# First attention of a decoder kernel: shifted fp32r scores with keys on partitions in place of fp32 scores and transposed probabilities

## The chip, the cores and the metric

The kernel runs on one core of a Trainium2 chip. The metric is the device time of one launch in microseconds: 2348.76, the median of three runs (2346.62 to 2349.13). The names used below: TensorE (PE) multiplies matrices into PSUM, PEld is its loading of the stationary operand, VectorE (DVE) and ScalarE (ACT) work on SBUF and PSUM, GpSimd (POOL) on SBUF, and SyncE (SP) issues DMAs.

## The reference

The program is a decoder of two layers over x with 8 batches of 128 tokens and 512 channels. The change touches only the first step of the first layer, an attention of 32 heads of 16 channels whose output is added to x and then normalized:

```python
q, k, v = (proj(w_q), proj(w_k), proj(w_v))
scores = jnp.einsum('bhqd,bhkd->bhqk', q, k) / jnp.sqrt(jnp.float32(D_K))
attn = jax.nn.softmax(scores, axis=-1)
out = jnp.einsum('bhqk,bhkd->bhqd', attn, v)
out = out.transpose(0, 2, 1, 3).reshape(B, S, HIDDEN)
return jnp.einsum('bse,oe->bso', out, w_o)
```

After it come a linear attention over a context, a LoRA layer, a state-space mixer (the longest stage), a second attention and a routed layer. They are the same before and after.

## The kernel before, in words

`attention0` works on four pairs of batches. All engines run their own instruction lists in order, and semaphores tie them together. An order written out by hand decides what each engine does next; three pairs run in a loop, the fourth stands behind it.

At the start SP loads the first inputs, four weights of 512x512 and the residual. Every weight is split into a high part in fp32r (ScalarE, L400, 128x2048) and a low remainder (VectorE, L414); a product of two split operands is three fp32r matmuls per block of 128 channels (`split_products`, L214 to 224). The inputs are transposed and split in the same way (L356, L419).

`project` makes keys and queries with channels on the partitions (two halves each, 24 matmuls of 256 columns a half) and values with tokens on the partitions (two batches, 12 matmuls of 512 columns each). ScalarE evacuates: keys to `kT` (L367), queries to `qz` (L373, in two parts with zeros between), values to `va` with a column of ones behind each head (L378). VectorE makes four masked copies of the keys in `km` (L432).

`attend` runs 16 units of four heads for each pair. A unit is one fp32 matmul of 512 columns for the scores (L531; two records), the maximum of each row (L455), the subtraction (L457), the exponential (L390), four transposes of the probabilities by TensorE (L491), their evacuation to `probsT` (L387) and four fp32 value products of 17 columns (L547; eight records), whose last column is the sum of the probabilities. After four units VectorE takes the reciprocal of 16 sums (L442) and multiplies (L443). TensorE starts unit i's scores, then the transposes of unit i-2, then the value products of unit i-3. At a pair's end the next inputs enter and are projected, then the attention output is transposed, split (L356, L419), multiplied with the output weight and added to the residual (L473); statistics for the norm follow (`norm.gather`, L194).

Two pairs of PSUM banks hold scores and evacuations; each use waits for the bank's last reader through a `Ring`.

Of the kernel before, what the change touches and what calls it, by code (L numbers as in the profile page):

```python
# [4 lines left out]
F32 = mybir.dt.float32  # L5
# [8 lines left out]
P = 128  # L14
# [257 lines left out]

def attention0(nc, c, t, res, norm, x, w_attn, later):
# [4 lines left out]

    with ExitStack() as s:
# [3 lines left out]
        def sem(name):  # L283
            return c.enter_context(nc.semaphore("a_" + name))

        banks = [s.enter_context(nc.psum_tensor(f"a_bank{i}", [P, D], F32)) for i in range(8)]
# [4 lines left out]
        raw = [sb(f"raw{i}", [P, KT, D]) for i in range(len(ORDER))]  # L291
        xin = sb("xin", [P, 2, D])
# [3 lines left out]
        qz, kT = sb("qz", [P, 2, KT, 2 * P]), sb("kT", [P, KT, 2 * P])  # L296
        km = sb("km", [P, 4, KT, 2 * P])
        va = sb("va", [P, 2, H0, DK0 + 1])
        shifted, probs, probsT = sb("shifted", [P, 2, D]), sb("probs", [P, 2, D]), sb("probsT", [P, 2, D])
        peak = sb("peak", [P, 2, 4])  # L300
        rden = sb("rden", [P, H0 // 2])
        attn = sb("attn", [P, 2, D])

        NU = 16
        w_in = [sem(f"w_in{i}") for i in range(len(ORDER))]
        w_hi, w_lo, set_up = sem("w_hi"), sem("w_lo"), sem("set_up")
        x_in, res_in = sem("x_in"), sem("res_in")
        x_hi, attn_hi, km_ready = sem("x_hi"), sem("attn_hi"), sem("km")
        probs_ready, pv_done, chain = sem("probs"), sem("pv"), sem("chain")
        pair = lambda *names: [(n, j) for n in names for j in range(2)]  # L310

        ring_s = Ring(banks[0:2], sem("s_filled"), sem("s_freed"), list(range(NU)) + pair("x"), pair("x"))
        ring_o = Ring(banks[2:4], pv_done, sem("o_freed"), range(4))
        ring_a = Ring(banks[4:6], sem("a_filled"), sem("a_freed"), list(range(NU)) + pair("k", "q", "v"),
                      pair("k", "q", "v"))
        ring_v = Ring(banks[6:8], sem("v_filled"), sem("v_freed"), pair("attn", "out"))
        LINKS = NU + 4

        def run(eng, enter, project, attend):

            with eng.Fori(0, PAIRS - 1) as it:
                attend(it, lambda: enter(it, it + 1), lambda: project(it, it + 1))
            attend(PAIRS - 1, lambda: None, lambda: None)

        with nc.Block() as block:

            @block.sync
            def _(sp):
                sp.dma_start(xin[:, :, :], x[0:2, :, :].rearrange("b t d -> t b d")).then_inc(x_in, 16)
# [4 lines left out]

                def load(n):
                    sp.dma_start(xin[:, :, :], x[at(n * 2, 2), :, :].rearrange("b t d -> t b d")).then_inc(x_in, 16)

                ring_s.wait_taken(sp, None, ("x", 1))
                load(1)
                with sp.Fori(0, PAIRS - 2) as it:  # L340
                    ring_s.wait_taken(sp, it, ("x", 1))
                    load(it + 2)
# [3 lines left out]
            @block.gpsimd  # L346
            def _(pool):
                nc.gpsimd.memset(qz[:, :, :, :], 0.0).then_inc(set_up, 1)
                nc.gpsimd.memset(va[:, :, :, DK0:], 1.0).then_inc(set_up, 1)

            @block.scalar
            def _(act):
                act.sem_inc(ring_a.freed, 2)

                def high(dst, bank, j, done):
                    nc.scalar.activation(dst[:, :, j * P:(j + 1) * P], bank[:, :].rearrange("p (k n) -> p k n", k=KT),  # L356
                                         ACT.Copy).then_inc(done, 1)

                def enter(it, n):
                    for j in range(2):  # L360
                        high(xh, ring_s.to_read(act, it, ("x", j)), j, x_hi)

                def project(it, n):

                    for half in range(2):
                        bank = ring_a.to_read(act, it, ("k", half))
                        nc.scalar.activation(kT[:, 2 * half:2 * half + 2, :].rearrange("p k n -> p (k n)"),  # L367
                                             bank[:, :], ACT.Copy).then_inc(ring_a.freed, 1)
                    for half in range(2):
                        bank = ring_a.to_read(act, it, ("q", half))  # L370
                        for r in range(2):
                            rows = slice(64 * r, 64 * r + 64)
                            ins = nc.scalar.activation(  # L373
                                qz[rows, r, 2 * half:2 * half + 2, :].rearrange("p k n -> p (k n)"), bank[rows, :], ACT.Copy)
                        ins.then_inc(ring_a.freed, 1)
# [5 lines left out]
                def attend(it, enter_next, project_next):  # L381
                    for i in range(NU + 2):
# [5 lines left out]
                        if i < NU:  # L388
                            ring_s.wait_taken(act, it, i)
                            nc.scalar.activation(probs[:, i % 2], shifted[:, i % 2], ACT.Exp, scale=DK0 ** -0.5)\  # L390
                                .then_inc(probs_ready, 1)
# [1901 lines left out]
```

## Time and profile before

| | us |
|---|---|
| median of three runs | 2348.76 |
| the profiled execution's own time | 2350.0 |
| span in its profile, first to last instruction | 2348.3 |
| busy: PE | 2218.0 (94% of the span) |
| busy: PEld | 1786.1 (76%) |
| busy: DVE | 1599.1 (68%) |
| busy: ACT | 1188.1 (51%) |
| busy: POOL | 880.2 (37%) |

The busy times are of the whole execution, of which the first attention is the beginning; the shares of other stages hide it, so that stage has to be read in views that take a stretch of time. The profile's durations of a matmul include the time in which the next one already runs: the distance of two starts tells how long one holds TensorE. The mean granted TensorE clock over the execution is 0.972 of 2.4 GHz.

### The profile page before, as it was taken

What the parts mean: (1) busy time and instruction counts of PE and PEld (TensorE: products, weight loads), DVE (VectorE), ACT (ScalarE), POOL (GpSimd) and SP (SyncE); (2) the same over time, 40 slices, a digit from 0 to 9 for tenths busy, and PEclk for the clock granted to TensorE, in tenths of its full rate; (3) what the DMA queues carried; (4) which work ended last, traced back from release to release, by engine and by line L of the source; (5) the groups of instructions that cost most, each with busy time, mean ns of one, the idle gap of its engine ahead of it and who ended that gap; (6) DMA issues with size and microseconds to landing.
All of it is one profiled execution on the core that took longest, in us unless ns stands there. A gap on an engine that the chain in (4) does not pass through costs nothing. (4 is left out here: it accounts for less than half of the span.)

```text
span 2348.3 us, 40167 instructions
## 1 busy us (share of the span) xinstructions
PE 2218.0 (94%) x12992; PEld 1786.1 (76%) x12992; DVE 1599.1 (68%) x2358; ACT 1188.1 (51%) x1703; POOL 880.2 (37%) x583
## 2 busy tenths in 40 slices
PE   7999877999999999999999999999997799999987
PEld 6777666778878878878878877878876678777766
DVE  5445666886686686687687687687685665656567
ACT  4444423574574574574474475475473255545541
POOL 0000012484484484485385385385284100000001
PEclk9999888999999999999999999999998899999988
DMA  3000011111011011011011011011010200010000
GB/s 126 9 18 0 20 39 64 51 55 37 28 55 37 28 55 37 28 55 37 28 55 37 27 53 39 19 53 39 15 52 1 94 1 10 0 40 0 1 1 37
DMA packets 39422, 80.96 MB, mean 34 GB/s; under 512 B 8713, under 2 KB 10377, under 8 KB 39369
## 3 DMA queue, kind: packets, MB, share of 16 engines
q1 hardware_dynamic: 39288, 80.01, 10.1%
q8 instruction: 31, 0.51, 0.1%
q0 software_dynamic: 80, 0.26, 0.0%
q14 instruction: 23, 0.18, 0.0%
HBM read 77.37 MB, written 2.88 MB: 34 GB/s over the span
## 5 line engine op out<-in xcount | busy, mean ns | idle before, releaser
L1308 DVE SCALAR_TENSOR_TENSOR m_conv<-m_x,m_par,m_conv 128x508 f32<-128x508 f32 (+2 forms) x384 | 283.7, 739 | 26.0 <-ACT m_conv L1176 3.9
L1394 DVE TENSOR_TENSOR m_decay<-m_decay,m_cb 128x1024 f32<-128x1024 f32 x128 | 226.3, 1768 | 69.7 <-ACT m_decay L1252 69.7
L1149 POOL TENSOR_TENSOR m_yg<-m_yg,m_gate 128x512 f32 (+1 forms) x128 | 220.5, 1723 | 127.8 <-DVE m_yg L1413 86.0
L222 PE MATMUL m_x<-m_x_high,m_wih 128*128 128x512 f32 x512 | 221.0, 432 | 4.4 <-DVE m_conv L1308 4.4
L1422 DVE TENSOR_TENSOR m_ygl<-m_yg,m_ygh 128x512 fp32r<-128x512 f32 x128 | 88.9, 695 | 180.7 <-ACT m_ygh L1169 179.9
L1252 ACT ACTIVATE m_decay<-m_decay 128x1024 f32<-128x1024 f32 x128 | 135.9, 1062 | 144.6 <-DVE m_decay L1403 139.1
L1122 POOL TENSOR_TENSOR m_wil<-m_raw_in,m_wih 128x1024 fp32r<-128x1024 f32 x64 | 206.6, 3228 | 0.0
L222 PE MATMUL m_y<-m_woh,m_ygh 128*128 128x512 f32 x512 | 202.7, 396 | 2.0 <-DVE m_ygl L1422 1.4
L1169 ACT ACTIVATE m_ygh<-m_yg 128x512 fp32r<-128x512 f32 x128 | 80.5, 629 | 241.8 <-PE m_y L222 233.1
L222 PE MATMUL m_x<-m_x_high,m_wil 128*128 128x512 f32 x512 | 201.6, 394 | 0.0
L222 PE MATMUL m_x<-m_x_low,m_wih 128*128 128x512 f32 x512 | 200.2, 391 | 0.0
L222 PE MATMUL m_y<-m_wol,m_ygh 128*128 128x512 f32 x512 | 200.1, 391 | 0.0
L222 PE MATMUL m_y<-m_woh,m_ygl 128*128 128x512 f32 x512 | 200.1, 391 | 0.0
L222 PE MATMUL m_g<-m_x_high,m_wih 128*128 128x512 f32 x512 | 199.2, 389 | 0.0
L222 PE MATMUL m_g<-m_x_low,m_wih 128*128 128x512 f32 x512 | 199.2, 389 | 0.0
L222 PE MATMUL m_g<-m_x_high,m_wil 128*128 128x512 f32 x512 | 199.1, 389 | 0.0
L1155 POOL TENSOR_TENSOR m_squares<-m_squares,m_gate 128x512 f32<-128x512 f32 x128 | 166.1, 1298 | 10.0
L1403 DVE TENSOR_SCALAR m_decay<-m_d 128x1024 f32<-128x1024 f32 x128 | 155.6, 1216 | 5.6 <-DVE m_cb L1320 5.6
L1954 PE MATMUL c_bank<-c_km,c_qz 128*128 128x512 f32 x256 | 140.4, 632 | 2.7 <-DVE c_work L1852 2.5
L1152 POOL TENSOR_TENSOR m_gate<-m_yg 128x512 f32 (+1 forms) x128 | 133.4, 1042 | 18.9 <-POOL m_yg L1149 7.3
L791 POOL TENSOR_TENSOR res<-f_xs,f_bias 128x512 f32 (+1 forms) x8 | 12.7, 1586 | 337.6 <-DVE f_xs L210 337.6
L1122 POOL TENSOR_TENSOR m_ygl<-m_raw_bc,m_ygh 128x512 fp32r<-128x512 f32 x16 | 20.2, 1284 | 317.0 <-ACT m_ygh L1169 317.0
(369 smaller groups left out, 5396.2 us busy)
## 6 DMA issues: line engine op xcount, KB each, us to landing
m_raw_in<-in_w_chunks SPq DMA_DIRECT2D x64, 512.0 KB, 3.3
m_raw_out<-in_w_out SPq DMA_DIRECT2D x64, 256.0 KB, 3.5
a_raw<-in_w_attn SPq DMA_DIRECT2D x4, 1024.0 KB, 9.5
m_raw_bc<-in_w_bc SPq DMA_DIRECT2D x8, 512.0 KB, 4.5
a_xin<-in_x SPq DMA_DIRECT2D x4, 512.0 KB, 3.5
res<-in_x SPq DMA_DIRECT2D x1, 2048.0 KB, 17.5
l_cin<-in_ctx SPq DMA_DIRECT2D x8, 256.0 KB, 2.6
m_diff_s<-cs_parts SPq DMA_DIRECT2D x128, 6.0 KB
```

Source lines behind the costliest of these rows:

```text
L222: ins = nc.tensor.matmul(out, a, b, start=first and k == 0 and m == 0, stop=last and k == n - 1 and m == 2)
L1122: nc.gpsimd.tensor_tensor(dst, src, high_part.bitcast(F32), ALU.subtract).then_inc(done, 1)
L1149: nc.gpsimd.tensor_tensor(y, y, gate[:, i, half], ALU.mult).then_inc(gated, 1)
L1152: nc.gpsimd.tensor_tensor(gate[:, i, half], y, y, ALU.mult).then_inc(squared, 1)
L1155: nc.gpsimd.tensor_tensor(sums, sums, gate[:, i, half], ALU.add).then_inc(summed, 1)
L1169: nc.scalar.activation(dst, src, ACT.Copy, scale=scale).then_inc(done, 1)
L1252: nc.scalar.activation(decay[:, half], decay[:, half], ACT.Exp).then_inc(decayed, 1)
L1308: ins = nc.vector.scalar_tensor_tensor(out=acc[:, :, d:], in0=bank[:, :, :P - d], scalar=taps(TAPS - 1 - d), in1=acc[:, :, d:], op0=ALU.mu ...
L1394: nc.vector.tensor_tensor(decay[:, half], decay[:, half], cb[:, 4 * half:4 * half + 4, :].rearrange("p b l -> p (b l)").unsqueeze(1) .to_b ...
L1403: nc.vector.tensor_scalar(decay[:, half].rearrange("p h n -> p (h n)"), bank[:, :], 0.0, None, ALU.min).then_inc(ring_d.freed, 1)
L1422: nc.vector.tensor_tensor(ygl[m][:, :, :], yg[:, 4 * m:4 * m + 4, b * P:(b + 1) * P], ygh[m][:, :, :].bitcast(F32), ALU.subtract).then_inc ...
L1954: nc.tensor.matmul(bank[:, :].rearrange("p (h k) -> p h k", h=M1), qz[:, r, e, j * P:(j + 1) * P], km[:, :, e, j * P:(j + 1) * P], start=T ...
```

## The change

The scores are computed twice. A new class `Octets` runs 8 octets for each pair; an octet is eight heads of one batch.

- The projected keys and queries of a half are staged as a high and a low fp32r part (`stage`: ScalarE, then VectorE). Packing matmuls with 0/1 selections (`pe_pack`, two of 512 columns for each of 4 groups and of 4 halves) put a head's channels on 24 of 32 partitions, in three roles. ScalarE and VectorE copy the packed queries to `qp` and the packed keys to `kp`, the keys twice (x = 0, 1), each time masked by a column of scales and biases, so that `kp` also holds ones in a row of its own.
- First pass (`pe_scores`): four fp32r matmuls of 256 columns with queries on the partitions. VectorE takes the negated maxima of 128x1024 (`dve_peaks`), splits them into a high and a low part of 8 values each in `z`, TensorE transposes `z` to 16 rows (`pe_turn`), ScalarE copies these (`act_take`) and SP writes them with four small DMAs into spare rows of `qp` (`sp_shift`), beside the ones in `kp`.
- Second pass (`pe_shifted`): eight fp32r matmuls of 128 columns with keys on the partitions give scores that are already shifted. ScalarE's exponential of 128x1024 writes them to `pt` (`act_exp`). The transposes of probabilities and their evacuations go away, and so does the subtraction.
- The value products (`pe_values`) are eight fp32 matmuls of 128 columns with 64 stationary columns, values and ones, that write to the lower or upper half of the PSUM partitions. Their output has the channels on the partitions, so the transposes of the attention output go away. For each bank, which holds two octets, ScalarE copies the sums to `den` in four instructions (`act_dens`), VectorE takes a reciprocal of 128x256 and multiplies in four instructions (`dve_divide`), and GpSimd splits the result (`pool_split`, two operations of 128x256).
- The order: the loops over pairs are written out. TensorE works three octets ahead with the first pass, two ahead with the transpose. The output product and the residual addition of a pair move into the next pair's first two octets (`outward`, `add`). PSUM is now one double bank for the first pass, two double banks that serve transposes, shifted scores and the projections, and two for outputs. `kp` lies on the memory of the raw weights, so its first and second half wait for the splits of two and of four weights. The input tile is shared with the next stage's context tile, whose loads wait for the last transposes of the inputs. Zero and selection tiles are set up by GpSimd at the start (`prepare`). The stage's semaphores are cleared at its end, with a barrier.

```diff
-                            nc.tensor.matmul(bank[:, :].rearrange("p (h k) -> p h k", h=4),
-                                             qz[:, r, e, j * P:(j + 1) * P], km[:, :, e, j * P:(j + 1) * P],
-                                             start=True, stop=True).then_inc(ring_s.filled, 1)
...
+class Octets:
...
+        self.stage = [[sb(f"stage{i}{x}", [P, 2, 2 * P], F32R) for x in "hl"] for i in range(2)]
+        self.qp = sb("qp", [P, KT, 4, 2 * P], F32R)
+        self.va = sb("va", [P, self.groups * 96])
+        self.z, self.peak = [sb(f"z{i}", [P, 16], F32R) for i in range(2)], sb("peak", [P, 2, 8])
+        self.tc = [sb(f"tc{i}", [16, P]) for i in range(2)]
+        self.pt = [sb(f"pt{i}", [P, 8, P]) for i in range(2)]
+        self.den = sb("den", [P, 2, P])
...
+    def pe_pack(self, pe, it, name, part, kp):
+
+        nc, which = self.nc, 0 if name == "q" else 2
+        self.freed(pe, it, (name, part))
+        hi, lo = self.stage[part]
+        for c in range(4):
+            bank = self.to_fill(pe, it, ("p" + name, part, c))
+            nc.tensor.matmul(bank, self.sel[:, which, c], hi[:, :, :].rearrange("p e n -> p (e n)"), start=True, stop=False)
+            nc.tensor.matmul(bank, self.sel[:, which + 1, c], lo[:, :, :].rearrange("p e n -> p (e n)"),
+                             start=False, stop=True).then_inc(self.filled, 1)
+
+    def act_packs(self, act, it, name, part, kp):
...
+                for x in range(2):
+                    ins = nc.scalar.activation(kp[:, es, c, x, :], bank, ACT.Identity, scale=self.column[:, x:x + 1],
+                                               bias=self.column[:, 2 + x:3 + x])
...
+    def pe_scores(self, pe, g, kp):
+
+        it, n = divmod(g, self.n_oct)
+        if n:
+            pe.wait_ge(self.peaked, g)
+        for rows, e, c, toks, at0 in self.products(n):
+            ins = self.nc.tensor.matmul(self.bank_s[:, at0:at0 + 2 * P].rearrange("p (x k) -> p x k", x=2),
+                                        self.qp[rows, e, c, toks], kp[rows, e, c, :, toks], start=True, stop=True)
+        ins.then_inc(self.scored, 1)
+
+    def pe_turn(self, pe, g, ident):
+        pe.wait_ge(self.shift_lo, g + 1)
...
+        self.nc.tensor.transpose(self.bank_t[g % 2][0:16, 0:P], self.z[g % 2][:, :].bitcast(F32), ident[:, :])\
+            .then_inc(self.turned, 1)
+
+    def pe_shifted(self, pe, g, kp):
+
+        it, n = divmod(g, self.n_oct)
+        pe.wait_ge(self.shift_in[g % 2], 16 * self.shift_dmas * (g // 2 + 1))
+        pe.wait_ge(self.taken, min(g + 3, (it + 1) * self.n_oct))
+        for rows, e, c, toks, at0 in self.products(n):
+            for x in range(2):
+                ins = self.nc.tensor.matmul(self.bank_t[g % 2][:, at0 + x * P:at0 + (x + 1) * P], kp[rows, e, c, x, toks],
+                                            self.qp[rows, e, c, toks], start=True, stop=True)
+        ins.then_inc(self.scored_t, 1)
+
+    def pe_values(self, pe, g):
...
+            elif q >= 2:
+                pe.wait_ge(self.divided, 4 * it + q - 1)
...
+            ins = self.nc.tensor.matmul(self.bank_o[q % 2][64 * side:64 * side + 64, at0:at0 + P],
+                                        self.va[:, v_at:v_at + 64], self.pt[g % 2][:, h],
+                                        start=r == 0 and side not in begun, stop=True, skip_group_check=True)
...
+    def dve_peaks(self, dve, g):
...
+        nc.vector.tensor_reduce(peak, self.bank_s[:, :].rearrange("p (h k) -> p h k", h=8), axis=AX.X, op=ALU.max,
+                                negate=True).then_inc(self.peaked, 1)
...
+        nc.vector.tensor_copy(hi, src).then_inc(self.shift_hi, 1)
+        dve.wait_ge(self.shift_hi, g + 1)
+        nc.vector.tensor_tensor(lo, src, hi.bitcast(F32), ALU.subtract).then_inc(self.shift_lo, 1)
...
+    def sp_shift(self, sp, g):
...
+        for i, c in enumerate(cs):
+            sp.dma_start(self.qp[step * 3 // 4::step, e, c, j * P:(j + 1) * P].bitcast(F32),
+                         self.tc[g % 2][width * i:width * (i + 1), :]).then_inc(self.shift_in[g % 2], 16)
+
+    def act_exp(self, act, g):
+        act.wait_ge(self.scored_t, g + 1)
...
+        self.nc.scalar.activation(self.pt[g % 2][:, :, :].rearrange("p h n -> p (h n)"), self.bank_t[g % 2][:, :], ACT.Exp,
+                                  scale=self.dk ** -0.5).then_inc(self.exped, 1)
...
+    def act_dens(self, act, it, q):
+        act.wait_ge(self.pv, it * self.n_oct + (q + 1) * self.per_bank)
+        if it or q:
+            act.wait_ge(self.divided, 4 * it + q)
+        for rows, _, dens in self.halves(q):
+            ins = self.nc.scalar.activation(self.den[rows, :, :], dens, ACT.Copy)
+        ins.then_inc(self.dens, 1)
+
+    def dve_divide(self, dve, it, q):
+        nc, k = self.nc, 4 * it + q
+        dve.wait_ge(self.dens, k + 1)
+        nc.vector.reciprocal(self.den[:, :, :], self.den[:, :, :]).then_inc(self.inverted, 1)
...
+        for rows, values, _ in self.halves(q):
+            ins = nc.vector.tensor_tensor(self.attn[q % 2][rows, :, :], values, self.den[rows, :, :], ALU.mult)
+        ins.then_inc(self.divided, 1)
```

ScalarE's order in the projection of a pair:

```diff
+                def project(it):
+                    if it == 0:
+                        weight(0)
+                    stage(it, "k", 0)
+                    stage(it, "k", 1)
+                    if it == 0:
+                        weight(1)
+                        act.wait_ge(columns_made, 4)
+                        act.wait_ge(w_lo, 2)
+                    core.act_packs(act, it, "k", 0, kp)
+                    stage(it, "q", 0)
+                    if it == 0:
+                        weight(2)
+                        weight(3)
+                        act.wait_ge(w_lo, 4)
+                        act.wait_ge(core.selected, core.n_prepared())
+                    core.act_packs(act, it, "k", 1, kp)
+                    stage(it, "q", 1)
```

VectorE's order over the octets of a pair:

```diff
+                for it in range(PAIRS):
+                    project(it)
+                    for s in range(-3, NO + 3):
+                        if s + 3 < NO:
+                            core.dve_peaks(dve, it * NO + s + 3)
+                        if s < -1 and it:
+                            add(it - 1, s + 3)
...
+                        if core.ends_bank(s - 3):
+                            core.dve_divide(dve, it, (s - 3) // core.per_bank)
+                        if s == NO - 2 and it < PAIRS - 1:
+                            low(it + 1)
```

TensorE's order, behind the projection and a fill of three first passes, two transposes and, from the second pair on, the output products of the pair before:

```diff
+                    for s in range(NO + 1):
+                        if s + 2 < NO:
+                            core.pe_turn(pe, first + s + 2, t["ident"])
+                        if s + 3 < NO:
+                            core.pe_scores(pe, first + s + 3, kp)
+                        if s < NO:
+                            core.pe_shifted(pe, first + s, kp)
+                        if s:
+                            core.pe_values(pe, first + s - 1)
+                        if s == NO - 2 and it < PAIRS - 1:
+                            enter(it + 1)
```

## Rows read from the trace of the kernel before

**Rows 1.** Windows: stretch, length, busy PE, PEld, DVE, ACT, POOL; clock, DMA share, GB/s
```profile
41.70:68.60 26.90, 26.90 (x176) 20.57 (x175) 18.96 (x31) 15.16 (x26) 0.00 (x0) 1.00 0.00 1
```

**Rows 2.** Timeline of DVE: start us, us, line, operation, idle before
```profile
36.56 0.69 DVE L455 TENSOR_REDUCE a_peak<-a_bank 128x4 f32<-128x512 f32 x1 [9.75 <-PE a_bank L531]
...
98.30 0.69 DVE L455 TENSOR_REDUCE a_peak<-a_bank 128x4 f32<-128x512 f32 x1
...
267.67 1.28 DVE L194 BATCH_NORM_STATS2 norm_stats<-res 128x6 f32<-128x512 f32 x2
```

**Rows 3.** Timeline of the start, ACT, DVE and PE
```profile
13.10 1.91 ACT L400 ACTIVATE a_wh_q<-a_raw 128x2048 fp32r<-128x2048 f32 x1 [0.80 <-DMA a_raw<-in_w_attn]
...
15.04 2.29 DVE L414 TENSOR_TENSOR a_wl_q<-a_raw,a_wh_q 128x2048 fp32r<-128x2048 f32 x1 [0.42 <-ACT a_wh_q L400]
...
23.44 0.60 ACT L367 ACTIVATE a_kT<-a_bank 128x512 f32<-128x512 f32 x1 [2.43 <-PE a_bank L222]
...
35.40 1.12 PE L531 MATMUL a_bank<-a_km,a_qz 128*128 128x512 f32 x2 [0.77 <-ACT a_va L378]
```

**Rows 4.** Timeline of PE, consecutive fp32r matmuls of 256 and 128 columns
```profile
24.20 0.28 PE L222 MATMUL a_bank<-a_xh,a_wl_q 128*128 128x256 f32 x1
24.32 0.28 PE L222 MATMUL a_bank<-a_xh,a_wh_q 128*128 128x256 f32 x1
...
340.34 0.27 PE L222 MATMUL f_h<-f_xh,f_al 128*128 128x128 f32 x1
340.45 0.27 PE L222 MATMUL f_h<-f_xh,f_ah 128*128 128x128 f32 x1
```

**Rows 5.** Timeline of PE around matmuls on column halves
```profile
516.53 0.39 PE L222 MATMUL m_g<-m_x_low,m_wih 128*128 128x512 f32 x1
516.75 0.39 PE L222 MATMUL m_g<-m_x_high,m_wil 128*128 128x512 f32 x1
517.07 1.97 PE L1580 MATMUL m_y<-m_decay,m_xdt 128*64 128x128 f32 x32
518.97 0.39 PE L1554 MATMUL m_d<-m_diff_l,m_diff_s 27*128 27x512 bf16 x2
```

**Rows 6.** Groups of DVE by form: count, busy us, mean ns, idle
```profile
L1403 DVE TENSOR_SCALAR m_decay<-m_d 128x1024 f32<-128x1024 f32 x128 | 155.6, 1216 | 5.6 <-DVE m_cb L1320 5.6
...
L171 DVE TENSOR_TENSOR m_n<-m_n 128x8 f32<-128x8 f32 x24 | 4.0, 167 | 0.8
...
L442 DVE RECIPROCAL a_rden<-a_bank 128x16 f32<-128x16 f32 x16 | 4.0, 250 | 4.2 <-PE a_bank L547 4.2
...
L1836 DVE RECIPROCAL c_rden<-c_bank 128x32 f32<-128x32 f32 x16 | 5.6, 350 | 4.3 <-PE c_bank L1970 4.3
...
L443 DVE TENSOR_TENSOR a_attn<-a_bank,a_rden 128x256 f32<-128x256 f32 x16 | 6.8, 424 | 0.6
```

**Rows 7.** Groups of ACT by form
```profile
L1252 ACT ACTIVATE m_decay<-m_decay 128x1024 f32<-128x1024 f32 x128 | 135.9, 1062 | 144.6 <-DVE m_decay L1403 139.1
...
L806 ACT ACTIVATE f_hh<-f_h 128x128 fp32r<-128x128 f32 x8 | 2.2, 278 | 35.3 <-PE f_h L222 35.3
```

**Rows 8.** Timeline of SP's queue, two small DMAs
```profile
440.85 0.31 SPq L1067 DMA_DIRECT2D m_diff_s<-cs_parts  x1
441.27 0.24 SPq L1070 DMA_DIRECT2D m_diff_l<-cs_parts  x1
```

**Rows 9.** DMA view: issues, KB each, median us to landing
```profile
cs_parts<-m_yg SPq DMA_DIRECT2D x3, 256.0 KB, 2.0
...
mix_amp<-in_amp SPq DMA_DIRECT2D x1, 0.5 KB, 6.9
```

**Rows 10.** Groups of POOL by form
```profile
L1122 POOL TENSOR_TENSOR m_ygl<-m_raw_bc,m_ygh 128x512 fp32r<-128x512 f32 x16 | 20.2, 1284 | 317.0 <-ACT m_ygh L1169 317.0
```

**Rows 11.** Windows view, two stretches of the next stages
```profile
285.00:290.00 5.00, 3.37 (x29) 2.90 (x28) 4.62 (x13) 3.32 (x8) 0.00 (x0) 1.00 0.27 91
...
315.00:320.00 5.00, 1.11 (x4) 0.71 (x4) 3.35 (x13) 1.91 (x3) 1.61 (x1) 0.50 0.00 0
```

More of the change, by code:

```diff
@@ L283, in sem, with psum @@
         def sem(name):
-            return c.enter_context(nc.semaphore("a_" + name))
-        banks = [s.enter_context(nc.psum_tensor(f"a_bank{i}", [P, D], F32)) for i in range(8)]
+            own.append(nc.alloc_semaphore("a_" + name))
+            return own[-1]
+        def psum(name, width):
+            return s.enter_context(nc.psum_tensor("a_" + name, [P, width], F32))
         ORDER = "kqvo"
@@ L290, in attention0 @@
         wl = {n: sb(f"wl_{n}", [P, KT, D], F32R) for n in ORDER}
[L291 to L292 removed]
+        xin = later.tile
         xh, xl = sb("xh", [P, KT, 2 * P], F32R), sb("xl", [P, KT, 2 * P], F32R)
         oh, ol = sb("oh", [P, KT, 2 * P], F32R), sb("ol", [P, KT, 2 * P], F32R)
[L296 to L298 removed]
@@ L299, in attention0 @@
[L299 to L304, printed above, removed]
+        with ExitStack() as early:
+            raw = [early.enter_context(nc.sbuf_tensor(f"a_raw{i}", [P, KT, D], F32)) for i in range(4)]
+        kp = sb("kp", [P, KT, 4, 2, 2 * P], F32R)
+        core = Octets(nc, s, sem, "a", LAYOUT0, psum("s", 2 * D), [psum(f"t{i}", 2 * D) for i in range(2)],
+                      [psum(f"o{i}", D) for i in range(2)])
@@ L305, in attention0 @@
+        NO = core.n_oct
         w_in = [sem(f"w_in{i}") for i in range(len(ORDER))]
-        w_hi, w_lo, set_up = sem("w_hi"), sem("w_lo"), sem("set_up")
+        w_hi, w_lo, columns_made = sem("w_hi"), sem("w_lo"), sem("columns")
         x_in, res_in = sem("x_in"), sem("res_in")
-        x_hi, attn_hi, km_ready = sem("x_hi"), sem("attn_hi"), sem("km")
-        probs_ready, pv_done, chain = sem("probs"), sem("pv"), sem("chain")
-        pair = lambda *names: [(n, j) for n in names for j in range(2)]
@@ L312, in attention0 @@
[L312 to L323, printed above, removed]
+        x_filled, x_hi, x_lo = sem("x_filled"), sem("x_hi"), sem("x_lo")
@@ new lines, in stage, with values @@
+                def stage(it, name, part):
+                    bank = core.to_read(act, it, (name, part))
+                    nc.scalar.activation(core.stage[part][0][:, :, :].rearrange("p e n -> p (e n)"), bank, ACT.Copy)\
+                        .then_inc(core.stage_hi, 1)
+                def values(it, j):
+                    if it:
+                        act.wait_ge(core.pv, it * NO)
+                    bank = core.to_read(act, it, ("v", j))
+                    for beta in range(2):
+                        ins = nc.scalar.activation(core.value_target(j, beta), core.value_source(bank, beta), ACT.Copy)
+                    ins.then_inc(core.freed_a, 1)
@@ L486, in _ @@
+                for j in range(2):
+                    add(PAIRS - 1, j)
+                for j in range(2):
+                    dve.wait_ge(core.added, 2 * PAIRS - 1 + j)
+                    norm.gather(dve, 2 * PAIRS - 2 + j)
             @block.tensor
             def _(pe):
-                def transposes(src, ring, it, use):
-                    bank = ring.to_fill(pe, it, use)
-                    for k in range(KT):
-                        ins = nc.tensor.transpose(bank[:, k * P:(k + 1) * P], src[:, k * P:(k + 1) * P], t["ident"][:, :])
-                    ins.then_inc(ring.filled, 1)
@@ L567 @@
+                pe.wait_ge(w_lo, 4)
+                for j in range(2):
+                    outward(PAIRS - 1, j)
+    nc.clear_and_free_semaphores(own)
+    nc.all_engine_barrier()
 class Contexts:
```

514 lines of the change are left out of this document (341 added, 173 removed).

## The prediction

> **What bounds the kernel now.** Only the first stage changes, so I read that stage and carry the difference. First the table of windows over one pair's attention: TensorE is busy 26.90 of 26.90 us at granted clock 1.00, VectorE 18.96, ScalarE 15.16 [rows 1]. TensorE bounds this loop. Then VectorE's timeline for the pair's period: the first maximum of pair 0 starts at 36.56, of pair 1 at 98.30, so a pair takes 61.74 us, and the stage's last work, two row statistics, ends at 267.67 + 1.28 = 268.95 [rows 2]. Then the timeline of the start: the second half of the keys is evacuated at 23.44 and the first scores start at 35.40 [rows 3]. The chain of waits names lines of the last stage alone and is of no use here. All that follows the stage keeps its work, so the sum is the stage's new end minus 268.95.
>
> **TensorE's part per octet** (8 heads of one batch, replacing two of the old units). Full-clock fp32r matmuls of 256 columns start 0.12 apart, of 128 columns 0.11 (a run of twelve gives 0.107) [rows 4]. Scores: 4 x 0.12 = 0.48; one transpose 0.11; shifted scores: 8 x 0.107 = 0.86. The value products have the form of the later stage's matmuls on column halves, 128 rows by 64 columns: sixteen of them (32 records) start at 517.07 and the next work starts at 518.97, 1.90 in all [rows 5]. Sixteen at the 0.107 of a 128-column step are 1.71, so about 0.19 is lost at the exit, and the entry comes 0.32 after the last 512-column matmul where 0.22 is usual, 0.10 lost. Eight per octet: 0.86 + 0.29 = 1.15. Sum 2.60 an octet.
> The Trainium skill, "TensorEngine Tiling (Array Packing)", Key Properties, says that changing the tiling mode drains TensorE, and the change switches twice per octet. By that rule the drain falls on every octet; the trace's 0.29 is its price here, and without it an octet would be 2.31.
>
> **The loop's chain.** Four steps depend on each other: turn and scores of the next octet (0.11 + 0.48 and a tail of 0.16, since a 256-column matmul lasts 0.28), then VectorE's maximum over 128x1024, then two small operations, then the next turn. 128x1024 takes 1.22, an eight-element operation 0.17, with the hop 0.20 [rows 6]. So 0.75 + 1.22 + 0.40 + 0.08 for hops = 2.45. TensorE's own order gives more: turn, ScalarE's copy of it (128 columns, 0.28 [rows 7]; shifted waits for it, behind it values and the next turn), shifted 0.86, values 1.15: 0.62 + 0.86 + 1.15 = 2.63. I take 2.6 per octet; two old units take 4.3 (176 records at 14 a unit in 26.90 [rows 1]). ScalarE has 0.28 + 1.06 for the exponential [rows 7] and is hidden.
>
> **The shift's DMAs**, four an octet in SP's queue: issues start 0.42 apart [rows 8], the nearest landings are 2.0 for 256 KB and 6.9 for 0.5 KB [rows 9]. 4 x 0.42 + 2.0 + 0.28 = 4.0 or, at the far end, 8.9. The cover is two octets less the take, 4.9. I take the short landing, since the first row is an idle queue's: hidden.
>
> **The tail of a pair.** The divides of four banks come after the eighth maximum, each waiting for four ScalarE copies of denominators, and those for the divide before, as there is one buffer. Copies: 128x256 between the 0.28 of 128 and 1.06 of 1024 is 0.39, four in a row 1.45. Reciprocal over 128x256: 16 elements took 0.25, 32 took 0.35 [rows 6], 100 ns per 16, which gives 1.75. Bounds: 0.42 like an elementwise 128x256, 2.8 in proportion to the 32-element row. I take 1.75, nearest to the slope. Four multiplies of 0.42, overlapping: 1.45. Divide 3.2, bank 4.65.
> Let X be the end of the eighth maximum. Divide 0 to X+3.2; copies behind exponential 5 to 5.7; divide 1 to 8.95; next inputs' low parts to 10.25; value products 6 and 7 wait for divide 1 and end at 10.75. New keys start at X+10.8 and run 48 x 0.12 to 16.6. Divide 2 ends at 13.75, divide 3 at 18.4; only then VectorE splits the staged keys (0.7): the packing matmuls wait until X+19.1, a stall of 2.5.
> From there TensorE has 32 packing matmuls of 512 columns at 0.227 (spacing 0.22 to 0.23 [rows 5]), 7.3, all new, the queries 5.8 and values 5.4, and about 0.8 of waits for evacuations: X+38.4. Then the pipeline fills: three rounds of scores and maximum, the output products of the pair before (2 x 2.7) in the first two: 9.05. Five octets 13.0. Next X: 38.4 + 9.05 + 13.0 = **60.45 after this X**, against 61.74. Gain 1.3 a pair, 4 in three.
>
> **The start of pair 0.** Now ScalarE issues the staging of both key halves before the next weight's split. Keys' second half ends at 23.4 [rows 3]; staging to 24.0; weight copy 1.91 to 26.0; VectorE's split 2.29 [rows 3] to 28.3; packing copies (kp lies over the raw weights, so it waits) to 29.8; queries' first half, 24 matmuls, at half clock, since TensorE idled 4.5: to 34.9; staging, two weight copies, VectorE's two splits to 42.1; copies to 43.6; second half at half clock again to 48.7; values, packing, values, packing 2.7 + 1.8 + 2.7 + 1.8 with 0.4 of waits less overlap: **57.3** for the first scores, against 35.4. The half clock rests on a stretch of the next stages: busy 1.11 of 5 us, clock 0.50; busy 3.37 of 5, clock 1.00 [rows 11]. At half clock 24 such matmuls cost about 2.2 more.
> Fill without output products 7.4, five octets 13.0, and 2.5 for a half clock after a fill in which TensorE has little to do: X = 80.2.
>
> **The end.** Fourth X: 80.2 + 3 x 60.45 = 261.55. Divide 3 at X+18.3; GpSimd splits it, two operations of 128x256 at half of the 1.28 that 128x512 takes [rows 10]: 19.6; last output product 2.7, addition 0.7, statistics 0.6: 23.6; half clock after the idle 2.4: 26.0. End 287.6, with about 1.0 for clearing semaphores and a barrier 288.6. The other waits (setup by GpSimd, some 13 us before 23 us; input loads; six statistics in 0.7 gaps of the last pair) have cover; if the setup's were gone it would push the packing one for one.
> 288.6 - 268.95 = +19.6. On the profiled execution's 2350.0 that is 2369.6; the median of the three runs is 1.2 lower, so **2368**.
>
> **Rivals.**
> 1. Not slower: the chain of denominators and divides is short. If a bank's chain falls under about 2.9 (the reciprocal at 0.42, with copies beside it), values 6 and 7 wait for exponentials alone, the keys start at X+9.6, packing at 15.4 without a stall: 3.7 less in each of three pairs, and 8 less at the end: 19, giving **2349**, or 2340 when the clock also stays up (9.3 of the sum is half clock: 2.2 + 2.2 + 2.5 + 2.4). For it: an elementwise 128x256 takes 0.42. Against: both reciprocal rows. From 4.65 down to 2.9 the gain grows evenly.
> 2. The shift DMAs decide the loop: the round trip D gives an octet (D + 0.3)/2. With D = 8.9 it is 4.6, 2.0 more on five octets of four pairs, and two more at the tail: **2416**; at D = 6 it is 3.15, **2380**. For it: the 6.9 row. Against: the 2.0 row.
> 3. The loop runs at half clock, 1.2 GHz, as TensorE waits within each octet: matmul steps nearly double, 2.6 becomes 4.7, 2.1 on 7 octets of four pairs: **2427**. Against: 3.37 busy of 5 at clock 1.00 [rows 11], and the loop is fuller than that.
>
> **How the numbers follow.** Forecast 0.55 (own range 2357 to 2382: reciprocal at either end shifts it by -11 or +13), rival 1 0.25, rival 2 0.12, rival 3 0.08. What a measurement of this kernel can tell from no change is about 0.2%, 4.7 us. Rival 1 with the clock kept is faster, 0.15; without it the same, 0.10; all else is slower, 0.75. The range takes rival 1 nearly whole and most of rival 2: 2340 to 2392.
>
> **What would show it.** Right: first scores near 57; reciprocals of 128x256 near 1.75; octets 2.6 apart by the maxima; first maxima of pairs about 60 apart; a wait of TensorE for staged keys at each pair's start; stage end near 288. Wrong: reciprocals under 1 us, pairs less than 57 apart, or an octet's takes waiting for the shift DMAs.

## The result, and the profile after

The changed kernel takes 2394.78 us (median of four runs, 2394.27 to 2396.95) against 2348.2 for the kernel before beside it: a ratio of 1.0201, 95% interval 1.0183 to 1.0219. It is slower, as forecast, but by 46.6 us where 19.6 were forecast, and the time lies outside the range. The profiled execution took 2394.27 us, its span is 2392.4; before it was 2350.0.

VectorE's timeline after (start, duration, line, operation, and in brackets the wait before it) holds the start of the first two pairs, the eighth maximum of pair 0 and the stage's last work, which answer to [rows 2]:

```profile
56.33 1.21 DVE L533 TENSOR_REDUCE a_peak<-a_s 128x8 f32<-128x1024 f32 x1
...
78.15 1.23 DVE L533 TENSOR_REDUCE a_peak<-a_s 128x8 f32<-128x1024 f32 x1 [1.12 <-PE a_s L486]
...
121.94 1.22 DVE L533 TENSOR_REDUCE a_peak<-a_s 128x8 f32<-128x1024 f32 x1
...
309.14 1.27 DVE L194 BATCH_NORM_STATS2 norm_stats<-res 128x6 f32<-128x512 f32 x2
```

Pair 0 starts its first maximum at 56.33 and pair 1 at 121.94; pairs 2 and 3 follow at 189.94 and 260.07. The stage's last statistics end at 309.14 + 1.27 = 310.41, where they ended at 268.95 before. So 41.5 of the profiled execution's 44.3 lie in this stage.

The forecast counted from X, the end of the eighth maximum's small copies, 1.64 after that maximum starts. The eighth maxima start at 78.15, 141.73, 214.86 and 282.50, hence X at 79.79, 143.37, 216.5 and 284.14. Against the forecast:

| step | forecast | measured | difference |
|---|---|---|---|
| first X | 80.2 | 79.79 | -0.4 |
| three periods X to X | 3 x 60.45 = 181.35 | 63.58, 73.13, 67.64 = 204.35 | +23.0 |
| from the last X to the last statistics' end | 26.0 | 26.27 | +0.3 |
| what comes after the stage | +1.0 | +2.8 | +1.8 |

The four differences add up to the 24.7 by which 44.3 is more than 19.6. Nearly all of the miss is in the periods. The windows view (stretch; length, busy PE, PEld, DVE, ACT, POOL; granted clock, DMA share, GB/s) shows what is new in them. Before, the clock stayed at 1.00 over the loop of a pair [rows 1]. After, the same 26.9 us hold the end of pair 0's projection, its fill (the first maxima, until shifted scores and value products run too) and its first octets; the other lines are the fills of pairs 1 and 2 and what follows:

```profile
41.70:68.60 26.90, 21.34 (x100) 18.53 (x101) 11.78 (x20) 7.24 (x16) 0.00 (x0) 0.75 0.01 2
120.00:125.00 5.00, 5.00 (x28) 4.19 (x27) 3.31 (x6) 1.53 (x4) 0.00 (x0) 1.00 0.00 0
127.00:132.00 5.00, 3.20 (x22) 2.52 (x20) 3.18 (x5) 0.53 (x2) 0.00 (x0) 1.00 0.01 3
195.00:200.00 5.00, 3.21 (x20) 2.67 (x18) 3.18 (x5) 0.53 (x2) 0.00 (x0) 0.90 0.01 3
200.00:205.00 5.00, 4.79 (x27) 4.32 (x28) 2.12 (x6) 2.07 (x3) 0.00 (x0) 0.50 0.02 5
205.00:210.00 5.00, 5.00 (x36) 4.55 (x34) 1.57 (x3) 1.41 (x3) 0.00 (x0) 0.50 0.01 2
210.00:215.00 5.00, 4.82 (x40) 4.05 (x38) 1.71 (x4) 2.06 (x5) 0.00 (x0) 0.73 0.02 5
```

Two fills can be compared, as pair 2's repeats pair 1's 68.0 us later: the same work, and in both a wait of 1.79 (to 130.20 and to 198.20). In pair 1's, TensorE is busy 3.20 of 5 us and keeps its 2.4 GHz; in pair 2's, busy 3.21, it falls to 1.2 GHz and stays there for some 13.7 us (by the granted clocks 0.90, 0.50, 0.50 and 0.73 of the last four lines), in which it waits only 0.2. So neither the busy share nor the wait tells the two apart; what does is not shown. What a fallen clock costs can be read in TensorE's timeline, one octet at each level:

```profile
74.61 0.28 PE L496 MATMUL a_t<-ident,a_z 128*16 128x128 f32 x1
74.64 0.72 PE L486 MATMUL a_s<-a_kp,a_qp 128*128 128x256 f32 x4
75.33 1.08 PE L506 MATMUL a_t<-a_qp,a_kp 128*128 128x128 f32 x8
76.34 1.09 PE L523 MATMUL a_o<-a_pt,a_va 128*64 128x128 f32 x16
77.36 0.28 PE L496 MATMUL a_t<-ident,a_z 128*16 128x128 f32 x1
...
205.90 0.38 PE L496 MATMUL a_t<-ident,a_z 128*16 128x128 f32 x1
205.93 1.20 PE L486 MATMUL a_s<-a_kp,a_qp 128*128 128x256 f32 x4
206.93 1.80 PE L506 MATMUL a_t<-a_qp,a_kp 128*128 128x128 f32 x8
208.66 1.98 PE L523 MATMUL a_o<-a_pt,a_va 128*64 128x128 f32 x16
210.57 0.38 PE L496 MATMUL a_t<-ident,a_z 128*16 128x128 f32 x1
```

At full clock an octet takes 77.36 - 74.61 = 2.75, at half clock 210.57 - 205.90 = 4.67, with no wait in either. The forecast's 2.6 was near the first.

VectorE's tail of pair 0, where reciprocals answer to the two short ones of [rows 6]:

```profile
85.96 1.75 DVE L589 RECIPROCAL a_den<-a_den 128x256 f32<-128x256 f32 x1 [2.75 <-ACT a_den L583]
87.74 1.72 DVE L594 TENSOR_TENSOR a_attn<-a_o,a_den 32x256 f32<-32x256 f32 x4
89.50 1.29 DVE L751 TENSOR_TENSOR a_xl<-a_s,a_xh 128x512 fp32r<-128x512 f32 x2
91.13 1.75 DVE L589 RECIPROCAL a_den<-a_den 128x256 f32<-128x256 f32 x1 [0.34 <-ACT a_den L583]
92.91 1.72 DVE L594 TENSOR_TENSOR a_attn<-a_o,a_den 32x256 f32<-32x256 f32 x4
96.30 1.75 DVE L589 RECIPROCAL a_den<-a_den 128x256 f32<-128x256 f32 x1 [1.66 <-ACT a_den L583]
98.08 1.72 DVE L594 TENSOR_TENSOR a_attn<-a_o,a_den 32x256 f32<-32x256 f32 x4
99.84 0.69 DVE L759 TENSOR_TENSOR a_stage0l<-a_t,a_stage0h 128x512 fp32r<-128x512 f32 x1
```

The reciprocal takes 1.75, as the slope of two short ones gave. Banks follow 5.17 apart (85.96, 91.13, 96.30), not 4.65, and the staged keys are split at 99.84, which is X + 20.05 instead of X + 18.4.

### The profile page after: what moved, and what is told of

It reads as the page before. It is cut to its first block and busy times, and to the rows that moved or that the text cites. A ratio compares the mean times of both kernels' runs of the same rounds, so it can differ in the third digit from the quotient of the medians.

```text
span 2392.4 us, 40279 instructions
## 1 busy us (share of the span) xinstructions
PE 2218.9 (93%) x13120; PEld 1798.6 (75%) x13120; DVE 1633.7 (68%) x2418; ACT 1198.3 (50%) x1743; POOL 904.3 (38%) x643
## 5 line engine op out<-in xcount | busy, mean ns | idle before, releaser
L1912 PEld LDWEIGHTS m_y<-m_decay,m_xdt 128*64 128x64 f32 x2048 | 111.2, 137 | 27.8 <-issue 27.8
```

The lines of the kernel that those rows point to most:

```text
L1912: ins = nc.tensor.matmul(bank[h * HD:(h + 1) * HD, cols], xdt[:, half, b, h * HD:(h + 1) * HD], decay[:, half, h, cols], start=True, stop= ...
```

## The experiments

Theory: the miss is TensorE's clock, which falls in the waits of fill and tail. Rivals: the tail's chain of denominators; the shift's DMAs; the start. Times are medians; the kernel before, run beside them, lay between 2347.3 and 2350.4, and 2394.8 is the changed kernel's.

**1. Keep the clock up.** Matmuls that nobody reads in TensorE's waits, into banks that are free then. Not shown below: 20 and 30 in pair 0's packing, two times 12 in its fill, and 1 and 5 ahead of the value products of a pair's third and fourth bank.
```diff
+    def pe_filler(self, bank, n):
+        for _ in range(n):
+            self.nc.tensor.matmul(bank, self.filler[:, 0:P], self.filler[:, 0:2 * P], start=True, stop=True)
...
+        self.pe_filler(self.bank_t[g % 2][:, D:D + 2 * P], 1 if n < 4 else 6 if n == 5 else 2)
         pe.wait_ge(self.shift_in[g % 2], 16 * self.shift_dmas * (g // 2 + 1))
...
+                    core.pe_filler(core.bank_s[:, 0:2 * P], 22 if it else 0)
                     core.pe_pack(pe, it, "k", 0, kp)
...
                     core.freed(pe, it, ("v", 1))
+                    core.pe_filler(core.bank_t[1][:, D:D + 2 * P], 12)
```

> Theory (clock): the three pair periods came out 63.6 to 73.1 us instead of the forecast 60.45 because TensorE's granted clock falls to half in the waits of the fill and of the tail, and the octets that follow it cost 4.7 to 5.2 us apart instead of 2.76. This kernel puts matmuls that nobody reads (128 x 256, into banks that are free then) into those waits, so that TensorE has work there; about 1 to 4 of them stand in every octet too, some 0.1 to 0.4 us each octet of TensorE's time. If the clock is the cause, the granted clock of the stage is 1.00 nearly throughout, the periods fall to 60 to 63 us and the time by 12 to 25 us, to 2370 to 2383. Rival (the chain of denominators, with TensorE merely idle beside it): the clock rises but the periods stay, the time is within 5 us of 2394.8 or slower by the fillers' own time, up to 10 us.

Measured 2372.92, 22 us less; ratio to before 1.0100 (1.0081 to 1.0118). The windows of two fills and the stretches behind them:

```profile
125.00:130.00 5.00, 4.02 (x34) 3.62 (x32) 3.17 (x8) 1.49 (x3) 0.00 (x0) 1.00 0.01 3
...
250.00:255.00 5.00, 4.37 (x34) 3.81 (x32) 3.47 (x6) 0.82 (x3) 0.00 (x0) 1.00 0.01 2
255.00:260.00 5.00, 4.65 (x46) 4.28 (x48) 4.14 (x8) 2.27 (x5) 0.00 (x0) 1.00 0.03 7
```

The granted clock is 1.00 from 50 us to the end of the last pair's loop, and all three periods X to X are alike, 63.12, 63.11 and 63.12, together 189.35. So 204.35 - 189.35 = 15.0 of the periods were the clock, and 3.1 more came with the first X, now at 76.7. The stage ends 18.0 earlier (292.38); the rest of the 22 lies outside of it. The theory holds for the larger part. It doesn't hold for all: at full clock a period is 2.67 longer than the forecast's 60.45. From the first maximum of a pair to its eighth it is 19.75, and the forecast's 22.05 from first scores to X is 19.6 by the same marks (less 0.8 and 1.64); the other 2.5 are in the tail, some 0.4 of them by the unread matmuls themselves (the second and third reciprocal of a tail start 5.61 apart here, 5.17 after the change).

**2. Price the reciprocal.**
```diff
-        nc.vector.reciprocal(self.den[:, :, :], self.den[:, :, :]).then_inc(self.inverted, 1)
-        dve.wait_ge(self.inverted, k + 1)
```

> Leaves out the four reciprocals of each pair (the products are multiplied by the sums themselves); nothing else changes. It prices the rival, the chain of denominators in the tail of every pair: four banks a pair, each 1.75 us of VectorE between the copies of the sums and the products. If the whole chain stands on the path in the tail, each of four pairs loses 3 to 4 times 1.75 us, together 21 to 28 us, to 2367 to 2374. If the clock is the cause of the miss, the tail is shorter by the same chain, but the half-clock octets of the fill (some 2 us on each octet, 4 or 5 octets in a pair) stay, and periods stay above 60 us: 10 to 20 us faster at most. If neither (the start and the staging decide): within 3 us.

Measured 2368.35, 26 less, more than the clock theory allowed. Two things came together: from the eighth maximum to the next pair's first it is 39.1 in all three pairs (43.79, 48.21 and 45.21 after the change; 43.37 in experiment 1), and the drop of the clock at 145 us, which had begun in pair 1's tail, is gone. Half clock still follows the fills: first to eighth maximum 21.8 to 22.3, not 19.75. So the chain of denominators is on the path in the tail, with 43.37 - 39.1 = 4.3 a pair at full clock (the granted clock is 1.00 in all three tails here), less the 0.4 named above. Of the 20 that the three tails lose, some 12 are this and some 8 the clock, which no longer falls in them: the two causes aren't separate.

**3. The start.** The four weights split ahead of the first staging.
```diff
                     if it == 0:
-                        weight(0)
+                        for i in range(len(ORDER)):
+                            weight(i)
                     stage(it, "k", 0)
```
(the same for VectorE's `split`; the later calls go)

> All four weights are converted and split ahead of the first staging of pair 0 instead of two of them between and behind it. Asks what the start costs: the first maxima came at 56.33 us. If the order of ScalarE's and VectorE's work at the start decides, the first maxima come 3 to 12 us earlier and the whole time falls by that, to 2383 to 2392, with the later periods unchanged. If the loads of the tokens decide, or if the same sum of work is only put in another order, no change within 2 us, or slower by up to 4 us as the keys' staging comes later.

Measured 2384.03, 10.8 less. The first maximum starts at 44.47 instead of 56.33: ScalarE and VectorE did the weights between the stagings while TensorE waited. This was no miss of the forecast (57.3 for the first scores, about 55.5 measured); it is time that the change needn't have cost. The three periods add up to 204.1 as before, but are now 67.6, 68.9 and 67.6.

**4. The shift's DMAs.** Two of the four an octet.
```diff
-        for i, c in enumerate(cs):
+        for i, c in enumerate(cs[:2]):
```

> Leaves out two of the four transfers per octet that carry the maxima into the shift row (so half of the shift rows are stale); nothing else changes. Rival 2 (the chain of transfers of the maxima decides the octet): each octet is shorter by 0.84 us, the time by up to 32 octets times that, some 27 us, to 2368. If the transfers are hidden at the depth of two octets, as the forecast had it: within 3 us of 2394.8. The clock theory says the same: within 3 us.

Measured 2396.1: no difference. They are hidden, as forecast; rival 2 falls.

**5. Unread matmuls in the fill and the octets alone**: as in 1, but none in the projections, none ahead of the value products, and two in each of a pair's last four octets.

> The matmuls that nobody reads only in the fill and the octets of pairs 0 to 3, none in the tail after the eighth octet. Clock theory: the fill and the octets of every pair run at full clock, so that from a pair's first to its eighth maximum it is 18 to 20 us (19.8 to 24.9 after the change); what is left of the drop is the one that begins in a tail, at about 145 us, and it may come in other pairs now. 2376 to 2385 us. Rival (what the matmuls of the tail did was the gain): 2390 or more.

Measured 2380.96: 14 of the 22. First to eighth maximum 18.3 to 19.8 in all pairs, eighth to next first 44.3 to 44.4: the clock still falls in every tail, in the wait for the packing, as it did after the change (0.66 in 100 to 105 us). This kernel's windows:

```profile
95.00:100.00 5.00, 1.56 (x12) 1.36 (x12) 4.42 (x7) 1.62 (x4) 0.96 (x3) 0.95 0.00 0
100.00:105.00 5.00, 5.00 (x24) 4.30 (x25) 3.28 (x5) 2.90 (x4) 0.24 (x1) 0.71 0.00 0
```

**6. A second buffer for the sums**, so that ScalarE's copies don't wait for VectorE's products.
```diff
-        self.den = sb("den", [P, 2, P])
+        self.den = [sb(f"den{i}", [P, 2, P]) for i in range(2)]
...
-        if it or q:
-            act.wait_ge(self.divided, 4 * it + q)
+        if 4 * it + q >= 2:
+            act.wait_ge(self.divided, 4 * it + q - 1)
```

> Two buffers for the sums, so that ScalarE copies the sums of the next bank while VectorE still inverts and multiplies those of the last; the arithmetic is unchanged. If the pace of a bank in the tail is the chain of copies, reciprocal and products, 5.17 us each as the changed kernel's trace has it, it falls to VectorE's own 3.5 to 3.7, and the tail of each pair loses 3 to 5 us: 10 to 17 us in all, to 2378 to 2385. If a tail waits for something else by then (the staging or the projection of the next pair), less than 4 us.

Measured 2380.95, 14 less. VectorE's timeline, where the last reciprocal follows 3.55 behind the third with no wait (5.17 after the change):

```profile
91.11 1.75 DVE L590 RECIPROCAL a_den<-a_den 128x256 f32<-128x256 f32 x1 [0.25 <-ACT a_den L583]
92.90 1.72 DVE L595 TENSOR_TENSOR a_attn<-a_o,a_den 32x256 f32<-32x256 f32 x4
94.66 1.75 DVE L590 RECIPROCAL a_den<-a_den 128x256 f32<-128x256 f32 x1
```

Only this handover is shorter, by 1.6, and the two tails at full clock fall to 41.17: 2.2 less than in experiment 1, whose unread matmuls account for some 0.4 of it. The clock moved with it: pair 2 now runs from first to eighth maximum in 19.8 (24.9 after the change), and the tail behind it falls to half clock instead and takes 47.1. Where the clock falls isn't fixed to a pair.

**7. The edits of 1, 3 and 6 together**, with 2 and 2 unread matmuls in pair 0's packing instead of 20 and 30.

> The three together: matmuls that nobody reads in TensorE's waits, the four weights split ahead of the first staging, two buffers for the sums. If the three causes are separate (clock 22 us and start 11 us by their own runs, the denominators' pace some 10 us by theory), the gains add up to some 43 us: 2345 to 2357, about the kernel before. If they share their time (a shorter tail also kept the clock up, so that both gains are one), 2360 to 2368.

Measured 2356.65, ratio 1.0043 (1.0029 to 1.0057): 38 less, of 46 that the three gave singly.

**8. VectorE's order in the tail.** The last bank's division behind the first staged low part.
```diff
                     stage(it, "k", 0)
+                    if it:
+                        core.dve_divide(dve, it - 1, 3)
                     stage(it, "k", 1)
```

> Only VectorE's order in the tail: the low parts of the first two staged heads of the next pair's keys come ahead of the last bank's reciprocal and products instead of behind them. Theory (VectorE's chain holds the packing back): the packing comes up to 3.5 us sooner in each of three pairs, as the staged keys wait for nothing else by then, 6 to 10 us in all, to 2385 to 2389; a second gain is possible where the shorter wait keeps the clock from falling. Rival (the keys' own products end as late as the reciprocal): within 3 us.

Measured 2385.52, 9 less: the eighth maximum to the next first is 42.4 in every pair, together 10 less than after the change. VectorE's chain does hold the packing back, but the order itself gives only some 1 us a pair at most (43.37 in experiment 1 at full clock). The larger part is the clock, which is 1.00 in all three tails here and fell in each of them after the change.

**9. The edits of 1, 3, 6 and 8, with fewer unread matmuls**; the output weight's conversion behind the first packing (the diff is against 7).
```diff
-        self.pe_filler(self.bank_t[g % 2][:, D:D + 2 * P], 1 if n < 4 else 6 if n == 5 else 2)
+        self.pe_filler(self.bank_t[g % 2][:, D:D + 2 * P], (1, 1, 0, 0, 0, 6, 2, 2)[n])
-                    core.pe_filler(core.bank_s[:, 0:2 * P], 22 if it else 0)
+                    core.pe_filler(core.bank_s[:, 0:2 * P], 16 if it else 0)
```

> The three edits together, and VectorE's order of the run beside this one, fewer of the matmuls that nobody reads (none in octets 2 to 4 of a pair, 16 instead of 22 ahead of the packing), and the output projection's weight converted behind the first packing. If the terms add up, 2.5 us from each of three tails, 2 us from the start and 2 us from the octets come off the 2356.7 of the three together: 2343 to 2349, level with the kernel before or a little faster. If the clock falls again with fewer such matmuls: 2352 to 2365.

Measured 2356.62, no gain over 7. TensorE's timeline of pair 0's tail says why:

```profile
63.80 1.08 PE L512 MATMUL a_t<-a_qp,a_kp 128*128 128x128 f32 x8 [1.35 <-ACT a_tc L559]
64.80 1.13 PE L530 MATMUL a_o<-a_pt,a_va 128*64 128x128 f32 x16
65.86 0.38 PE L501 MATMUL a_t<-ident,a_z 128*16 128x128 f32 x1
...
84.67 2.08 PE L483 MATMUL a_s<-a_wh_k 128*128 128x256 f32 x16
86.58 0.40 PE L447 MATMUL a_t<-a_stage0h,a_sel 128*128 128x512 f32 x1
```

Behind a wait of 1.35 without unread matmuls the clock fell (0.28 became 0.38 for one transpose) and the tail took 44.46; behind the same wait in pairs 1 and 2 (to 128.01 and 189.22) it stayed, with tails of 41.4. And the 16 ahead of the packing (L447) now delayed it by 1.9: they start at 84.67, behind the keys' products, when the staged low part has been ready since 83.4.

**10. Mended.** Eight unread matmuls in that wait, none ahead of the packing, 28 ahead of the last output products, which start on the products of the bank they overwrite instead of on its split.
```diff
+        self.pe_filler(self.bank_t[g % 2][:, D:D + 2 * P], (1, 1, 1, 1, 8, 6, 2, 2)[n])
...
-                    pe.wait_ge(core.o_lo, 4 * it + 3 + j)
+                    pe.wait_ge(core.o_lo, 4 * it + 2 + 2 * j)
+                    pe.wait_ge(core.divided, 4 * it + 3 + j)
```

> The run of the five edits mended where its trace lost time. No unread matmuls ahead of the packing, since TensorE comes there straight from the keys' products now and the 16 held the packing back by 1.9 us in three pairs: 5.7 us. Eight of them in the wait of octet 4, after which the clock fell in pair 0 (a tail of 44.46 us against 41.4 in the others): 3 us. 28 of them ahead of the last output products, and these start on the products of the bank instead of on its split: 2 to 4 us at the end. If the terms add up, 2343 to 2347, level with the kernel before (2347) or up to 0.2 per cent faster. If the packing turns out to be held by something else (the staged low part or the clock), 2350 to 2356.

Measured 2352.63, ratio 1.0019 (1.0010 to 1.0028): 4 less, not the 10 that the terms gave. All three periods X to X are 60.5, where 64.2, 61.2 and 61.2 stood. The packing starts without delay, but now waits 1.34 inside (to 84.56 in pair 0) for VectorE's second staged low part: most of the 1.9 is lost again.

**11. One step more:** the last bank's reciprocal between the two staged low parts, its products behind the packing copies.
```diff
                     if it:
-                        core.dve_divide(dve, it - 1, 3)
+                        core.dve_invert(dve, it - 1, 3)
                     stage(it, "k", 1)
...
                     core.dve_packs(dve, it, "k", 0, kp)
+                    if it:
+                        core.dve_weigh(dve, it - 1, 3)
```

> The mended version with one more step: the last bank's reciprocal comes between the two staged low parts, its products behind the first packing copies. TensorE's wait of 1.34 us inside the packing, for the second low part, should fall by about 1 us in each of three pairs, and 12 more unread matmuls stand in its last wait: 2348 to 2351, against 2352.6. If the products behind the packing hold up the second packing instead, no change.

Measured 2348.74 (11 runs), before beside it 2347.51 (15 runs); ratio 1.0004, 0.9995 to 1.0013: level with the kernel before, not faster. Periods are 59.3.

**12. The kernel of 11 without the unread matmuls.**

> The kernel of the run beside this one with every unread matmul taken out and all else kept: what the clock costs once the other causes are mended. Theory (the clock falls wherever TensorE waits in fill and tail, whatever the reason of the wait): half-clock stretches are back in every pair's fill, periods are 63 to 67 us instead of 60, and the time is 10 to 20 us longer than beside it. Rival (shorter waits alone keep the clock up, so that the unread matmuls are needless): within 4 us of the run beside it.

Measured 2365.64, 16.9 more; the periods are 64.5, 61.6 and 61.7, two of them under the 63 expected. Its windows of pair 1's fill:

```profile
110.00:115.00 5.00, 3.21 (x19) 2.49 (x17) 3.64 (x8) 0.27 (x1) 0.00 (x0) 1.00 0.01 2
115.00:120.00 5.00, 4.89 (x24) 4.28 (x25) 2.82 (x5) 1.44 (x3) 0.00 (x0) 0.59 0.03 6
120.00:125.00 5.00, 5.00 (x33) 4.55 (x32) 1.49 (x3) 1.29 (x2) 0.00 (x0) 0.50 0.01 2
125.00:130.00 5.00, 5.00 (x35) 4.48 (x36) 1.82 (x6) 1.36 (x3) 0.00 (x0) 0.54 0.01 2
```

The tails are at full clock here (39.6, as in 11); every fill is followed by a half-clock stretch, and first to eighth maximum is 21.7 to 24.9 instead of 18.3 to 19.75. So with the shorter waits the clock stays up in the tails, but not behind the fills.

## Why the prediction was right, and where it failed

- **Octet.** 2.75 measured, 2.6 forecast; by starts, turn and scores take 0.72 (0.59 forecast), shifted scores 1.01 (0.86), values 1.02 (1.15). The values' 1.02 is 0.16 above eight steps of 0.107, the shifted scores ahead of them are 0.15 above theirs, together about the 0.29 that the older stage's rows gave. Experiment 1 puts the 0.15 at the entry of the values: shifted scores that an unread matmul follows take 0.84 (142.35 to 143.19), and that matmul, ahead of the values, 0.26 where 0.12 is usual. The Trainium skill, "TensorEngine Tiling (Array Packing)", Key Properties, has TensorE drain at a change of tiling mode. The trace agrees, with a loss at each end of the values. What the octet has more than forecast, 0.15, is nearly all in turn and scores, which the forecast put at bare steps.
- **Reciprocal.** 1.75 forecast, 1.75 measured.
- **The tail: right in kind, too small.** The term "bank 4.65" was mis-sized. Copies of the sums measured 1.53, products 1.72, and with the handovers a bank takes 5.17. At full clock a period is 2.67 longer than forecast, 8.0 in three pairs; of the 2.67, 2.5 are in the tail (experiment 1, some 0.4 of them its own); experiments 2 and 6 shorten that chain, 8 moves it aside, and the tail is shorter each time.
- **The loop's clock: the step that failed.** The dismissal of rival 3, "3.37 busy of 5 at clock 1.00, and the loop is fuller than that", took one stretch of another stage for a rule. It asked only about a full loop. But each pair's loop begins with a fill in which TensorE waits for maxima, and the forecast priced a fall after a fill for pair 0 alone (2.5) and at the end (2.4). The clock fell around every pair and gave 15.0 of the 23.0 that the periods missed (experiment 1; experiment 12 shows the same by its loss). Rival 3 was a whole loop at half clock; what happened is three or four of a pair's seven distances between maxima lengthened by it in three of four pairs, and a fall in each tail.
  The Trainium skill, "TensorE: Matmul & The Clock Gate", HAM oscillation — how this bites in real kernels, describes a kernel whose bursts of matmuls each start at the lower clock again, as waits for DMAs of some 3 to 5 us between them let it fall. The half clock behind the fills agrees in kind. It doesn't agree in the length of the wait: 1.79 us was the longest between 191 and 202 us, and the measurement decides.
- **The shift's DMAs hidden:** right (experiment 4). **First X:** 79.79 against 80.2, a start 1.8 early and a fall of the clock that cost 3.5 where 2.5 stood (first to eighth maximum 21.82, in experiment 1 18.27). **The end:** 26.27 against 26.0. **After the stage:** +2.8 instead of +1.0. No run here looked for the difference, but the same later stages take 2078.4 to 2082.1 in the profiles of the experiments (2079.4 before, 2082.0 after, from the stage's end to the last instruction), so it is no larger than what executions differ by.

## What to carry to other kernels

A software pipeline that is refilled for each block pays for its fill twice: once as waits, and once more in the octets that follow, if TensorE's clock fell in it; look up the granted clock around each refill, not in the full loop alone. Of two refills alike in work and waits, one lost it and one did not, so a single refill at full clock proves nothing. A kernel that replaces work by a chain across engines should be costed by the tail of a block, where nothing covers the chain. Matmuls that nobody reads are a cheap test of whether the clock is the cause, and here a remedy too, as long as they end before the wait does.

## What the runs showed of the hardware that was not expected

- The clock fell where TensorE had hardly waited. In pair 2's fill it worked from 191 to 196.4 without a wait, then waited 1.79, worked 0.7 on a transpose and scores, and the shifted scores of 198.92 already took 1.84, which is half clock. The same work with the same wait in pair 1 (to 130.20) kept its clock. And once fallen it stayed at half for some 13.7 us, also in a stretch in which TensorE was busy 5.00 of 5 us (205 to 210).
- A further element costs a reciprocal the same at all sizes seen: 0.25 for 16, 0.35 for 32 and 1.75 us for 256 elements a partition lie on one line.
- One unread matmul in each octet (0.14) costs nothing that the distance of the maxima shows: octets are 2.76 apart with it (experiment 1) and without (78.15 - 75.39 after the change). It fits between scores and shifted scores, whose starts are 0.69 apart in both.
